# A seven-layer graph network kernel: two PSUM buffers for the spread target rows of the 8-head layer, single ones for node sums and turned sums, and low one-hots with the tile index innermost

## What was changed

`h_ps` becomes two buffers, in banks 0-1 and 2-3; each holds only the 264 columns that the product reads (`H:TW`), not all 272, and L610 waits for the product before the last one. The transposed node sums, double in banks 2 and 3, become single in bank 7 (`edge_out_ps`, `edge_den_ps`); the node sums, double in banks 6 and 7, single in bank 6. The wait ahead of the transposes is for all windows of the group before. The low one-hots change their layout from tile, node to node, tile: their comparison runs over tiles innermost against a constant `iota_lo` that is built once ahead of the stage (128x2048, fp16), and TensorE reads the weights of one tile with a step of 16 elements.

```diff
--- before.py
+++ after.py
@@ -167,6 +167,7 @@
         in_row = sb("in_row", [P, TILES])
         lo_of = sb("lo_of", [P, TILES], F16)
         iota16 = sb("iota16", [P, KEYS], F16)
+        iota_lo = sb("iota_lo", [P, P, LO_TILES], F16)
         chunk_node = sb("chunk_node", [1, NCK], I32)
         starts = sb("starts", [P, NCK])
         firsts = sb("firsts", [P, NCK])
@@ -226,7 +227,7 @@
         src_tile = spread[:, 2560:2560 + TILES].bitcast(I32)
         key = spread[:, 2560:2560 + TILES]
         whole = spread[:, 2560 + TILES:2560 + TILES + PACKS].bitcast(I32)
-        lo_hot = [spread[:, b * LO_TILES * P // 2:(b + 1) * LO_TILES * P // 2].bitcast(F16).rearrange("p (t n) -> p t n", t=LO_TILES)
+        lo_hot = [spread[:, b * LO_TILES * P // 2:(b + 1) * LO_TILES * P // 2].bitcast(F16).rearrange("p (n t) -> p n t", t=LO_TILES)
                   for b in range(2)]
         more_at_end = 0
         more_key_hot = rows[:, more_at_end:more_at_end + PACK * KEYS // 2].bitcast(F16).rearrange("p (t n) -> p t n", t=PACK)
@@ -271,7 +272,7 @@
         pens_of_tile = rT[0:TQ, 1, 640:640 + 4 * PENS].rearrange("p (j w) -> p j w", j=4)
 
         ps = ctx.enter_context(nc.psum_tensor("ps", [P, 8, 512], F32))
-        h_ps = ps[:, 0:2, 0:TW]
+        h_ps = [ps[:, 0:2, 0:TW - 8], ps[:, 2:4, 0:TW - 8]]
         enc_ps = ps[:, 4, 0:2 * D].rearrange("p (t d) -> p t d", t=2)
         chunk_ps = [ps[:, 2 * b:2 * b + 2, 0:CC] for b in range(2)]
         adj_ps = [ps[:, 2 * b:2 * b + 2, 0:HALVES[0][1] * SPAN] for b in range(4)]
@@ -289,13 +290,14 @@
         gat_max_ps = ps[0:32, 1, 128:256]
         gat_ps = [ps[:, 2 + b, 0:D] for b in range(2)]
         gat_den_ps = [ps[0:4, 2 + b, D:D + P] for b in range(2)]
-        edge_den_ps = [ps[0:9, 2 + b, D:D + P] for b in range(2)]
+        edge_out_ps = ps[:, 7, 0:D]
+        edge_den_ps = ps[0:9, 7, D:D + P]
 
         den_ps = [ps[:, 6 + b, 0:9 * len(x)].rearrange("p (k h) -> p k h", h=9) for b, x in enumerate(DEN_PARTS)]
         turned_ps = [ps[:, 2 + 2 * b:4 + 2 * b, :].rearrange("p c (k d) -> p (c k) d", d=D) for b in range(3)]
         of_node_ps = turned_ps[0]
         gat_node_ps = [ps[:, 6 + b, 0:D + 4] for b in range(2)]
-        edge_node_ps = [ps[:, 6 + b, 0:TW] for b in range(2)]
+        edge_node_ps = ps[:, 6, 0:TW]
 
         tables = {l: nc.dram_tensor(f"table{l}", (NPAD, LAYERS[l][2]), F32, kind="Internal").ap() for l in ATT}
         scores = {l: nc.dram_tensor(f"scores{l}", (NPAD, 4 * PARTS), BF16, kind="Internal").ap() for l in (5, 6)}
@@ -603,11 +605,11 @@
                 if q == 0:
                     pe.wait_ge(edge_turned_ready, m + 1)
                 pe.wait_ge(span_landed[q], 32 * (m + 1))
-                if not (q == 0 and isinstance(m, int) and m == 0):
-                    pe.wait_ge(prod_ready, 4 * m + q)
+                if not (q < 2 and isinstance(m, int) and m == 0):
+                    pe.wait_ge(prod_ready, 4 * m + q - 1)
                 for i in range(2):
                     k = 2 * q + i
-                    ins = mm(ps[:, i, 0:TW], edge_turned[:, par, k, :], spans[:, k, :], start=True, stop=True)
+                    ins = mm(h_ps[q % 2][:, i, :], edge_turned[:, par, k, :], spans[:, k, H:TW], start=True, stop=True)
                 ins.then_inc(h_ready, 1)
 
             def turn_scores(n):
@@ -628,7 +630,7 @@
             def sum_tiles(par, b, ks):
 
                 for k in ks:
-                    ins = mm(edge_node_ps[par], edge_hot[par][:, k, :], src_rows(l, b)[:, k, 0:TW],
+                    ins = mm(edge_node_ps, edge_hot[par][:, k, :], src_rows(l, b)[:, k, 0:TW],
                              start=k == 0, stop=k == T - 1)
                 return ins
 
@@ -641,14 +643,14 @@
             def turned(par):
 
                 for f in range(FC):
-                    nc.tensor.transpose(gat_ps[par][:, f * P:(f + 1) * P], edge_sums[:, par, f * P:(f + 1) * P], ident[:, :])
-                return nc.tensor.transpose(edge_den_ps[par], edge_sums[:, par, D:D + 9], ident[:, :])
+                    nc.tensor.transpose(edge_out_ps[:, f * P:(f + 1) * P], edge_sums[:, par, f * P:(f + 1) * P], ident[:, :])
+                return nc.tensor.transpose(edge_den_ps, edge_sums[:, par, D:D + 9], ident[:, :])
 
             def turn_sums(g, b):
                 par = b % 2
                 pe.wait_ge(node_copied, g + 1)
                 if not (isinstance(g, int) and g == 0):
-                    pe.wait_ge(windows_done, g - 1)
+                    pe.wait_ge(windows_done, g)
                 turned(par).then_inc(sum_ready, 1)
 
                 def window(w):
@@ -714,7 +716,7 @@
                     if t % LO_TILES == 0:
                         pe.wait_ge(lo_made, t // LO_TILES + 1)
                     pe.wait_ge(key_made, t + 1)
-                    lo, hot = lo_hot[t // LO_TILES % 2][:, t % LO_TILES, :], key_hot[t % KEY_BUFS]
+                    lo, hot = lo_hot[t // LO_TILES % 2][:, :, t % LO_TILES], key_hot[t % KEY_BUFS]
                     for h, (at, end) in enumerate(HALVES):
                         ins = mm(adj_ps[j % 4][:, h, 0:(end - at) * SPAN], lo, hot[:, at * SPAN:end * SPAN],
                                  start=k == 0, stop=k == PACK - 1 and j == 0)
@@ -1089,8 +1091,8 @@
             def node_sums_out(g, j):
                 act.wait_ge(node_ready, g + 1)
                 nc.scalar.activation(edge_sums[:, j % 2, 0:D].rearrange("p (h d) -> p h d", h=H),
-                                     edge_node_ps[j % 2][:, H:TW].rearrange("p (h d) -> p h d", h=H)[:, :, 1:HEAD], ACT.Copy)
-                nc.scalar.activation(edge_sums[:, j % 2, D:D + 9], edge_node_ps[j % 2][:, 0:9], ACT.Copy).then_inc(node_copied, 1)
+                                     edge_node_ps[:, H:TW].rearrange("p (h d) -> p h d", h=H)[:, :, 1:HEAD], ACT.Copy)
+                nc.scalar.activation(edge_sums[:, j % 2, D:D + 9], edge_node_ps[:, 0:9], ACT.Copy).then_inc(node_copied, 1)
 
             def step(g, h, j):
                 n = None if is_last(g) else g + 1
@@ -1350,7 +1352,7 @@
                 at = 4 * m + q
                 dve.wait_ge(enc_copied, at + 1)
                 dve.wait_ge(h_ready, at + 1)
-                V.tensor_tensor(prod[:, q % 2, :, :], enc[:, q % 2, :, :], h_ps[:, :, H:TW], ALU.mult).then_inc(prod_ready, 1)
+                V.tensor_tensor(prod[:, q % 2, :, :], enc[:, q % 2, :, :], h_ps[q % 2], ALU.mult).then_inc(prod_ready, 1)
 
             def reductions(m, q):
                 if q == 0 and not (isinstance(m, int) and m == 0):
@@ -1419,9 +1421,9 @@
 
             def add_window(node, par):
                 dwin = den[0:H + 1, bass.ds(node, P)]
-                V.tensor_tensor(dwin, dwin, edge_den_ps[par], ALU.add)
+                V.tensor_tensor(dwin, dwin, edge_den_ps, ALU.add)
                 win = acc[:, :, bass.ds(node, P)]
-                return V.tensor_tensor(win, win, gat_ps[par].rearrange("p (f n) -> p f n", f=FC), ALU.add)
+                return V.tensor_tensor(win, win, edge_out_ps.rearrange("p (f n) -> p f n", f=FC), ALU.add)
 
             def add_group(g, par):
 
@@ -1441,8 +1443,8 @@
                     dve.reg_mov(node_reg, start + w * P)
                     dve.wait_ge(more_nodes, sum_turns.now() + 1)
                     V.tensor_copy(edge_sums[:, par, 0:D].rearrange("p (h d) -> p h d", h=H),
-                                  edge_node_ps[par][:, H:TW].rearrange("p (h d) -> p h d", h=H)[:, :, 1:HEAD])
-                    V.tensor_copy(edge_sums[:, par, D:D + 9], edge_node_ps[par][:, 0:9]).then_inc(more_copied, 1)
+                                  edge_node_ps[:, H:TW].rearrange("p (h d) -> p h d", h=H)[:, :, 1:HEAD])
+                    V.tensor_copy(edge_sums[:, par, D:D + 9], edge_node_ps[:, 0:9]).then_inc(more_copied, 1)
                     sum_turns.next()
                     dve.wait_ge(more_summed, turns.now() + 1)
                     add_window(V.snap(node_reg, min_val=0, max_val=N), par).then_inc(more_added, 1)
@@ -1517,8 +1519,8 @@
 
                 if b > 1:
                     dve.wait_ge(key_used, LO_TILES * (b - 1))
-                V.tensor_tensor(lo_hot[b % 2], iota16[:, 0:P].unsqueeze(1).broadcast_to([P, LO_TILES, P]),
-                                lo_of[:, b * LO_TILES:(b + 1) * LO_TILES].unsqueeze(2).broadcast_to([P, LO_TILES, P]),
+                V.tensor_tensor(lo_hot[b % 2], iota_lo[:, :, :],
+                                lo_of[:, b * LO_TILES:(b + 1) * LO_TILES].unsqueeze(1).broadcast_to([P, P, LO_TILES]),
                                 ALU.is_equal).then_inc(lo_made, 1)
 
             lo_hots(0)
@@ -2243,6 +2245,7 @@
             ch.then(V.tensor_scalar(windows[:, :], windows[:, :], 1.0, None, ALU.add))
             by_pack = lambda x: x[:, :].rearrange("p (g t) -> p g t", t=PACK)
             V.tensor_copy(iota16[:, :], iota[:, 0:KEYS])
+            V.tensor_copy(iota_lo[:, :, :], iota[:, 0:P].unsqueeze(2).broadcast_to([P, P, LO_TILES]))
```

## What the kernel has to compute

```python
h = (x @ W.T).reshape(n, 8, 32)                       # layer 0
h_src, h_dst = h[src], h[dst]
alpha = einsum('ehd,hd->eh', h_src, a_src) + einsum('ehd,hd->eh', h_dst, a_dst)
enc = relu(edge_attr @ edge_W.T + edge_b).reshape(-1, 8, 32)
alpha = leaky_relu(alpha + sum(enc * h_dst, axis=-1), 0.2)
ex = exp(alpha - segment_max(alpha, dst)[dst])
attn = ex / segment_sum(ex, dst)[dst]
out = segment_sum(h_src * attn[..., None], dst)
# layers 1 to 4 need, for every target node, the sum of the rows of its sources:
agg = segment_sum(x[src], dst)
```

## Where the time went without the edit

| what | value |
|---|---|
| time, median of 3 runs | 3378.81 us (3377.16 to 3385.23) |
| profiled execution, own time | 3369.06 us |
| its span | 3367.3 us |
| TensorE / VectorE / ScalarE / GpSimd busy | 80% / 54% / 37% / 46% |
| granted TensorE clock, mean | 0.89 |

### Profiler output for the unedited kernel

How to read it: one execution, slowest core, us unless ns; L and a number is a source line. 1 busy time by engine, 2 the same in 40 slices (tenths; PEclk the granted TensorE clock), 3 DMA queues, 4 the chain that set the end, 5 groups by cost and what they waited for, 6 DMA issues and landing times.

```text
span 3367.3 us, 50777 instructions
## 1 busy us (share of the span) xinstructions
PE 2709.2 (80%) x12657; PEld 1684.7 (50%) x12658; DVE 1816.8 (54%) x4825; ACT 1251.8 (37%) x3222; POOL 1534.2 (46%) x1469
## 2 busy tenths in 40 slices
PE   6887888888889999999997998466667856666665
PEld 4444555555555555555555455344545534444443
DVE  7996988988963000000003002466666537666665
ACT  3664555555543001001003003644444455444445
POOL 5931666666624004004004000577777447777760
PEclk8997999999989999999998999687787768888885
DMA  6445777777731331331330432455555335555541
GB/s 220 127 112 148 216 202 198 213 198 198 213 88 48 103 89 49 102 90 48 99 94 20 117 102 58 118 140 139 141 138 142 87 98 138 140 140 141 137 114 39
DMA packets 310911, 421.13 MB, mean 125 GB/s; under 512 B 56707, under 2 KB 245047, under 8 KB 310367
## 3 DMA queue, kind: packets, MB, share of 16 engines
q1 hardware_dynamic: 235679, 231.06, 23.7%
q0 software_dynamic: 60544, 173.03, 19.5%
q10 hardware_dynamic: 14400, 13.93, 1.5%
HBM read 378.03 MB, written 39.84 MB: 124 GB/s over the span
## 4 chain that ended last, share of the span: by engine, by line
PE 46%; POOL 18%; DVE 15%; issue 12%; ACT 3%; DMA 3%; DVEq 1%; SPq 0%; ACTq 0%; POOLq 0%
PE ps L760 24%; POOL rows L2151 18%; PE ps L631 5%; PE ps L610 4%; DVE norm L1530 3%; PE ps L1000 3%; PE ps L980 2%; DVE norm L1353 2%; DVE spread L1520 2%; DMA rows<-table,src_idx 1%; ACT norm L1171 1%; PE ps L920 1%; PE ps L817 1%; PE ps L597 1%; DVE al L1359 1%
## 5 line engine op out<-in xcount | busy, mean ns | idle before, releaser
L2151 POOL DMA_INDIRECT rows<-table,src_idx x1248 | 1320.7, 1058 | 538.4 <-issue 376.6
L760 PE MATMUL ps<-rows,rT 128*128 128x448 f16 x2800 | 764.3, 355 | 20.6 <-DMA rows<-adjacency 13.0
L760 PE MATMUL ps<-rows,spread 128*128 128x448 f16 x1400 | 496.4, 355 | 0.0
L760 PEld LDWEIGHTS ps<-rows,rT 128*128 128x128 bf16 x2800 | 275.2, 98 | 280.6 <-issue 28.0
L1565 DVE TENSOR_TENSOR rows<-ps,norm 128x896 f32<-128x896 f32 x21 | 22.9, 1092 | 635.4 <-PE ps L760 635.4
L2105 POOL CAST rT<-rows 128x1024 bf16<-128x1024 f32 (+1 forms) x28 | 26.6, 950 | 737.3 <-ACT rows L1295 509.1
L817 PE MATMUL ps<-rows,spread 128*128 128x260 f32 x832 | 289.1, 519 | 62.4 <-DVE rows L1676 62.3
L610 PE MATMUL ps<-rT,spread 128*128 128x272 f32 x832 | 251.0, 426 | 69.7 <-DVE norm L1353 67.7
L817 PE MATMUL ps<-rows,w_roots 128*128 128x260 f32 x832 | 254.2, 465 | 43.0 <-DVE rows L1676 43.0
L817 PEld LDWEIGHTS ps<-rows,spread 128*128 128x128 f32 x832 | 215.4, 267 | 119.8 <-DVE rows L1676 64.4
L1676 DVE TENSOR_TENSOR rows<-rows,ps 128x1024 f32<-128x1024 f32 x208 | 249.1, 1198 | 29.2 <-issue 21.6
(11 more groups left out here) (268 smaller groups left out, 4180.6 us busy)
## 6 DMA issues: line engine op xcount, KB each, us to landing
rows<-adjacency SPq DMA_DIRECT2D x140, 560.0 KB, 4.0
rT<-table SPq DMA_DIRECT2D x316, 136.0 KB, 3.1
spread<-in_tiles SPq DMA_DIRECT2D x104, 256.0 KB, 3.8
rows<-table,src_idx POOLq DMA_INDIRECT x1248
rT<-table ACTq DMA_DIRECT2D x100, 136.0 KB
w_table<-in_tiles SPq DMA_DIRECT2D x52, 256.0 KB
adjacency<-rT SPq DMA_DIRECT2D x4, 2800.0 KB, 14.0
adjacency<-acc SPq DMA_DIRECT2D x3, 2800.0 KB, 14.2
```

Of the source, the lines that this page charges most:

```text
L760: ins = mm(chunk_ps[c % 2][:, f, :], xp[k][:, t, f * P:(f + 1) * P], ring[q][:, i, :], start=t == 0 and k == 0, stop=t == ROWS - 1 and k = ...
L2151: pool.indirect_dma_start(src_rows(l, par)[:, k, :], None, tables[l][:, :], bass.IndirectOffsetOnAxis(ap=src_idx[:, g * T + k:g * T + k + ...
```

## Expected

The prediction took VectorE to set the pace in both places, with TensorE and ScalarE close behind in the count stage. It summed 3379 - 23 + 2 - 27 = 3331 us, 8 times in 10 between 3310 and 3358.

## Timing with the edit

The kernel now needs 1.3% less time.

| | before | after |
|---|---|---|
| time, median | 3377.98 us (3371.45 to 3385.23, 4 runs) | 3330.48 us (3327.53 to 3332.30, 4 runs) |
| ratio after to before | | 0.9868, 95% interval 0.9853 to 0.9883 |
| profiled execution, own time | 3369.06 us | 3330.89 us |
| its span | 3367.3 us | 3329.1 us |

The kernel is faster by 1.2 to 1.5%. The span of the profiled execution fell by 38.2 us, less than the 47.5 us between the medians: the profiled execution of before (3369.06 us) was shorter than each of its four timed runs. In a later comparison the same changed kernel had the ratio 0.9879 (0.9864 to 0.9894).

What follows compares the result with a forecast made beforehand.

Steps and rivals of the forecast that it cites:

- The low one-hots would take 1.2 us, not 2.3: Count stage, L1520: contiguous operands cut each comparison from 2288 ns to 1.2 us, saving 1.1 us in each of 26.
- Of 28 us, 23 would be kept in the count stage, less 2 us for the constant: Count stage: 28 us saved, 23 net after waits for TensorE and ScalarE; building the constant costs 2 us.
- Layer 0: 27 of 34 us saved: Layer 0: a second buffer lets TensorE spread ahead, saving 27 of the 34 us VectorE waits for L610.
- Single buffers for node sums and turned sums cost nothing: Layer 0: single buffers are emptied before TensorE comes to them again, so they cost nothing.
- The way to the other side: Count stage, L719: step-16 weight loads cost 0.15 us more for each of 832 tiles, 125 us; 3477 us; slower: 0.10.
- The sum of 48 us: Whole kernel: count stage 23 us saved, constant 2 us added, layer 0 27 us saved, from 3379 to 3331 us.

Runs made afterwards that it cites:

- two wide buffers: Kernel before with only layer 0's part of the change, its two spread buffers holding all 272 columns instead of 264: 3354.63 us against 3378.87 (0.9927).

## Looking back

### Why the prediction was right

The main cause of the 47.5 us between the medians (3377.98 to 3330.48 us) is that VectorE, which sets the pace in both places, got rid of 27.8 us of work in the count stage and of most of its wait for TensorE in layer 0. Layer 0's part alone gave 27 us (3378.4 to 3351.7 us), the new layout of the low one-hots alone 9 us (to 3369.2 us).

**The low one-hots would take 1.2 us, not 2.3: right, but the durations quoted for it give more.** The low one-hots are the comparisons of 2048 elements, one for four packs; a pack is four tiles. The estimate rested on a contiguous fp16 addition in the same trace: 176 ns for 64 elements and 218 ns for 128, so 1.5 elements a nanosecond. By that slope 2048 elements take 1.3 us, and 1.5 us with the part that does not grow with the size; 1.2 us does not follow from it. The 26 instructions took 1217 ns each instead of 2288. Both operands and the result now run contiguously in the innermost dimension; even two neighbouring elements are enough (1220 ns with two tiles innermost). The Trainium skill ("VectorE: DVE Perf Modes", section "The perf-mode tier table") gives 1224 ns for a two-operand instruction of 2048 bf16 elements in SBUF, at two elements a cycle, and 2293 ns for fp32 at one; the fp16 instructions here, after and before, took these two times.

**Of 28 us, 23 would be kept in the count stage, less 2 us for the constant: too much, and for another reason than was given.** In the first pair of traces the stage became 18.0 us shorter up to the first product (the multiplication of the spread rows with which layer 0 begins). In a second trace of the same kernel it was 9.4 us, and the layout alone gave 9 us by its medians. The prediction put the loss down to TensorE and ScalarE being close behind. The runs show a DMA in that place, the store of the count matrix, a term that was not in the sum. Between the issue of a store and the moment when ScalarE wants to clear that buffer again it copies eight packs. With a pack every 2.0 us that left a store 15.3 to 16.3 us, and no clearing waited for one in the trace of before. With a pack every 1.74 us it leaves 13.7 to 14.0 us, and the stores land in 13.5 to 15.3 us (medians): ScalarE waited 2.8 us in one trace of the changed kernel and 7.1 us in the other, its copies came late, and VectorE waited for TensorE behind them. With only 10 of the 25 blocks of each store the changed kernel ran in 3326.7 in place of 3337.5 us, and VectorE did not wait at all after the first 22 us of the stage, so TensorE and ScalarE alone would not have held it there. (Part of these 10.7 us, 2.4 us, is shorter instructions of VectorE and no wait.) Moving the clearing two packs later did not help (3337.9 us): ScalarE's work was then squeezed into fewer packs, so ScalarE is close behind as soon as it must clear faster.

In the first pair of traces the sum closes like this: VectorE's busy time fell by 26 us (the 27.8 us less what overlapped) and its idle time rose by 5 us, the start moved back by 1.6 us, of which the constant itself is 1.2 us, and the stretch between the last key one-hot and the first product took 1.4 us more. 3 us of the idle time lie at the start, where nothing was gained by being quick: VectorE fills its eight key buffers and waits for the first copy, and that waits for a clearing of 5.2 us which cannot begin before a store out of the same memory has landed (VectorE's wait there 4.4 us before, 7.4 us after).

**Layer 0: 27 of 34 us saved: right.** Layer 0 got 23.2 us shorter in the two traces and its part alone gave 27 us. The product's wait for the spread rows in the running part fell from 34.3 to 3.4 us. Two controls tie this to the second buffer: with all 272 columns in both buffers the gain is the same (3354.6 us against 3378.9 of the kernel before), and with one buffer, the 264 columns and the single sums it is gone (3384.1 against 3377.9 us). What was not saved appears in part as small waits of VectorE elsewhere, such as 6.1 us for the transposed scores where it was 1.3.

**Single buffers for node sums and turned sums cost nothing: not contradicted, and not shown.** With the single buffers and without the second spread buffer the ratio to the kernel before is 1.0013, with an interval from 1.0000 to 1.0027, so a cost of more than about 9 us is excluded and one of a few us is not.

**The way to the other side, weight loads too long to hide: it did not happen.** That rival put 0.15 us more on each of 832 loads. A load with a step of 16 elements takes 148 ns in place of 98, so 0.05 us more, and that is hidden behind matrix products that follow each other every 0.22 us. With weights read contiguously the kernel was not faster (ratio to the kernel before 0.9909, where the changed kernel has 0.9868 and 0.9879).

**The sum of 48 us is nearer to the medians than its terms are to the traces.** The terms measured 18.0 and 23.2 us in the first pair of traces, 41 together, where 21 and 27 were forecast. The ratio of the first comparison leaves 39 to 50 us, that of the later one (0.9879) 36 to 46. The agreement to a microsecond is chance. Layer 0's term is right to 4 us and its mechanism is shown; the term of the count stage is right only where the stores land early, and off by half where they land late.

### What to carry to other kernels

Before counting on a faster engine, work out how much sooner each DMA must land that frees a buffer, and not only which engine is the next one behind: here a store that was never waited for took back part of the gain. A wait between two engines over a single PSUM buffer that is seen in nearly every turn of a loop can be worth most of its length when the waiting engine sets the pace (here 23 to 27 of 34 us), and the banks for a second buffer came from pairs that did with one each, at a cost that these runs bound only to under 9 us. A layout chosen for one engine has a price on the one that reads it; with two elements innermost VectorE had its full gain and TensorE paid nothing.

### What the runs showed of the hardware

The time of a weight load of 128 fp16 columns grows with the step between them. The medians are 96 ns contiguous, 97 ns with a step of 2 elements, 113 ns with 4 (8 bytes), and 144 ns with 8 (16 bytes) as well as with 16 (32 bytes). So it stops growing at 16 bytes or below. The Trainium skill ("SBUF — State Buffer", section "Door 1: The DMA port swizzle") tells of lines of 16 bytes: accesses that stay in one line run at the full rate. That the time no longer grows once every element has a line of its own agrees with it, but a step of 8 bytes, two elements to a line, already costs 16 ns.

GpSimd's gathers depend on what VectorE runs beside them. In the kernel before, each gather lies between two low one-hots; its timeline, 169 to 178 us:

```profile
169.43 2.29 DVE L1520 TENSOR_TENSOR spread<-iota,lo_of 128x2048 f16<-128x2048 f16 x1
169.94 7.71 POOL L2151 DMA_INDIRECT rows<-table,src_idx  x1 [0.30 <-issue]
...
177.45 2.28 DVE L1520 TENSOR_TENSOR spread<-iota,lo_of 128x2048 f16<-128x2048 f16 x1
177.96 7.72 POOL L2151 DMA_INDIRECT rows<-table,src_idx  x1 [0.30 <-issue]
```

In this stretch a gather takes 7.7 us while VectorE runs one key one-hot behind the other, and only one goes through per low one-hot. In layer 0 and wherever VectorE stands idle in the count stage it takes 0.95 us; in the kernel with the new layout alone one took 3.74 us beside key one-hots and one 0.94 us during a wait of VectorE. With the shorter low one-hots the 32 gathers of the stage took 76.8 us in place of 133.0. They do not set the time of the stage: in a kernel with the old count stage (the one with two wide buffers) a gather took 8.0 us on average in place of 4.2, and the stage took 214.6 in place of 214.1 us from its first low one-hot to its last key one-hot. The Trainium skill ("SBUF — State Buffer", section "Who interferes with whom") says that a VectorE instruction with one input that runs in a two-port mode and a GpSimd instruction shut each other out for a whole instruction; that gathers wait beside the one-operand key comparisons agrees with it, and that they get through between them only rarely is not explained by these runs.
